# Weight steps as rows through DRAM instead of TensorE transposes, with all calls in another order

## Chip, core and metric

The kernel runs on one core of a Trainium2 chip. The metric is the device time of one execution in microseconds (us), lower is better; times of the whole kernel are medians of several runs.

## What is computed

The input x is 8 blocks of 128 x 512 (called tokens 0 to 7 here: each is a tile of 128 rows). For each tile the reference computes a linear layer with a low-rank mixture, then a layer norm, two linear layers whose inputs and weights are rounded to 8-bit steps, and adds x:

```
base = x @ W.T ; logits = x @ Wr.T + 5*onehot(id) ; gates = softmax of the top 2 of 8 experts
y    = base + 2 * sum_e gates[e] * (x @ A[e].T) @ B[e].T
h    = layernorm(y) * gamma + beta
h    = gelu(quant(h) @ quant(w1).T + b1)
out  = x + quant(h) @ quant(w3).T + b3
quant(v) = round(v / s) * s per row, s = max|v| / 127
```

The steps s of a weight belong to its rows, which are the columns of the product. The kernel multiplies integers and multiplies each column of the product by its weight step afterwards, so it needs the 512 steps of a weight as one row, present on all 128 partitions.

## The kernel before

All work is written out by hand as five instruction lists, one per engine; each engine runs its list strictly in order and waits on semaphores. SP issues all loads of x, the weights and the vectors first, and the stores of the results at the end. A call such as base(t, c) or largest(n, t) is one step for tile t; n is 0 for the first quantised layer (w1) and 1 for the second (w3).

TensorE: transpose_x(t) (L947) turns a tile; router(t) (L962) gives logits and low-rank parts; base(t, chunk) (L994) adds one of four chunks of x @ W.T in three passes, and lora(t) (L1003) closes the tile in bank_y and raises y_done. transpose_h(g) (L1010) turns the gated low-rank part of four tiles in bank_h. transpose_weight(n, half) (L1022), transpose_q(n, t) (L1048) and product(n, t) (L1063) serve the quantised layers.

VectorE: statistics(t) (L728) reads bank_y, normalise(t) (L746) writes ln; largest, step_of and inverse_of (L703 to L726) find the step of each row; rescale(n, t) (L761) multiplies a product by the row's step and by w_row[n]. For the weights, weight_amax(n, c) (L649) finds the largest value of each row, and weight_steps(n) (L655) turns these into w_step[n] and w_inv[n], both 128 x 4: weight row c*128 + p stands at partition p, column c.

ACT: high_x, high_W, high_h and router_part empty PSUM banks; round_weight(n, c) (L437) rounds a weight chunk with w_inv[n]; centre, round_q, integers, gelu and scale_token do one step of a tile each. GpSimd (POOL): router_sum, rstd_of, add_beta, add_b1, times_row, add_x and add_b3.

The row w_row[n] is made so: spread_steps(n) on TensorE (L1036) transposes each of the four columns of w_step[n], broadcast to 128 x 128, into bank_h, and copy_row(n) on ACT (L456) copies the bank to w_row[n]. bank_h is shared with transpose_h: spread_steps(0) waits for h_lo, spread_steps(1) for the first copy, transpose_h(1) for both copies. w_row[0] is read by rescale(0, t) from t = 0 on, w_row[1] by times_row(t) on POOL (L293) and, for the last four tiles, by rescale(1, t) and rescale_half on VectorE.

Of the kernel before, what the change touches and what calls it, by code (L numbers as in the profile page):

```python
# [33 lines left out]
P = 128  # L34
# [17 lines left out]
def program(nc, x, itok, W, Wr, A, B, gamma, beta, w1, b1, w3, b3, out):  # L52
# [7 lines left out]
    with ExitStack() as ctx:  # L60
# [3 lines left out]
        def sem(name):  # L64
            return ctx.enter_context(nc.semaphore(name))
# [113 lines left out]
        row_spread, row_copied = sem("row_spread"), sem("row_copied")  # L179
# [23 lines left out]

        block = ctx.enter_context(nc.Block())
# [7 lines left out]
        def _(sp):  # L212
# [43 lines left out]
        def _(pool):  # L256
# [36 lines left out]
            def times_row(t):  # L293

                s = t % OUT_BUFS
                if t == 0:
                    pool.wait_ge(row_copied, 2)
# [49 lines left out]
            add_b3(1)  # L347
            rstd_of(0)
            router_sum(4)
            rstd_of(1)  # L350
            add_beta(0)
            router_sum(5)
            router_sum(6)
            router_sum(7)
            bias_logits(1)
            add_beta(1)
            rstd_of(2)
            gate_h(1)
            add_beta(2)
            rstd_of(3)  # L360
            add_b3(2)
            add_beta(3)
            add_b1(0)
            add_b1(1)
            rstd_of(4)
            add_b1(2)
            add_b3(3)
            rstd_of(5)
            add_b3(4)
            add_b1(3)  # L370
            rstd_of(6)
            times_row(0)
# [14 lines left out]
        def _(act):  # L387
# [114 lines left out]
            high_x(1)  # L502
            high_x(2)
            router_part(0)
# [6 lines left out]
            high_W(2)  # L511
            high_W(3)
            router_part(3)
            exponential(0)
            high_x(5)
            high_B()
            high_h(0)
            high_x(6)
            high_x(7)
            round_weight(0, 0)  # L520
            router_part(4)
            round_weight(0, 1)
            copy_row(0)
            centre(0)
            centre(1)
            router_part(5)
            round_weight(0, 2)
            round_weight(0, 3)
            router_part(6)
            router_part(7)  # L530
            round_weight(1, 0)
            round_weight(1, 1)
            integer_weight(0, 0)
            exponential(1)
            round_q(0, 0)
            centre(2)
            copy_row(1)
            integers(0, 0)
            integer_weight(0, 1)
            round_q(0, 1)  # L540
            centre(3)
            round_weight(1, 2)
            round_weight(1, 3)
            high_h(1)
            integers(0, 1)
            gelu_table()
            round_q(0, 2)
            gelu(0)
            integers(0, 2)
            round_q(0, 3)  # L550
            integer_weight(1, 0)
            gelu(1)
            round_q(1, 0)
            gelu(2)
            integers(0, 3)
            integers(1, 0)
            round_q(0, 4)
            integers(0, 4)
            round_q(1, 1)
            integer_weight(1, 1)  # L560
            gelu(3)
            round_q(0, 5)
            round_q(1, 2)
# [5 lines left out]
            integers(1, 2)  # L569
            round_q(0, 6)  # L570
            scale_token(1)
            integers(1, 3)
            integers(0, 6)
            round_q(1, 4)
# [17 lines left out]
        def _(dve):  # L592
# [220 lines left out]
            weight_amax(0, 0)  # L813
            weight_amax(0, 1)
            low_x(4)
            low_W(1)
            low_W(2)
            sort_logits(0)
            differ(0)
            find(0)  # L820
            choose(0)
            gate(0)
            weight_amax(0, 2)
            low_W(3)
            weight_amax(0, 3)
            low_B()
            low_x(5)
            weight_steps(0)
            low_h(0)
            low_x(6)  # L830
            low_x(7)
            statistics(0)
            statistics(1)
            normalise(0)
            weight_amax(1, 0)
            normalise(1)
            weight_amax(1, 1)
            largest(0, 0)
            weight_amax(1, 2)
            weight_amax(1, 3)  # L840
            step_of(0, 0)
            weight_steps(1)
            largest(0, 1)
            sort_logits(1)
            find(1)
            inverse_of(0, 0)
            differ(1)
            choose(1)
            statistics(2)
            step_of(0, 1)  # L850
            gate(1)
            inverse_of(0, 1)
            normalise(2)
            statistics(3)
            largest(0, 2)
            normalise(3)
            rescale(0, 0)
            low_h(1)
            largest(0, 3)
            step_of(0, 2)  # L860
            step_of(0, 3)
            inverse_of(0, 2)
            rescale(0, 1)
            statistics(4)
            inverse_of(0, 3)
            centre(4)
            largest(1, 0)
            normalise(4)
            step_of(1, 0)
            rescale(0, 2)  # L870
            inverse_of(1, 0)
            largest(1, 1)
            largest(0, 4)
            step_of(0, 4)
            step_of(1, 1)
            statistics(5)
            inverse_of(0, 4)
            largest(1, 2)
            centre(5)
            inverse_of(1, 1)  # L880
            step_of(1, 2)
            normalise(5)
            rescale(0, 3)
            largest(0, 5)
            statistics(6)
            inverse_of(1, 2)
            step_of(0, 5)
            centre(6)
            inverse_of(0, 5)
# [8 lines left out]
            largest(1, 4)  # L898
            statistics(7)
            inverse_of(0, 6)  # L900
            centre(7)
            step_of(1, 4)
            normalise(7)
            inverse_of(1, 4)
# [31 lines left out]
        def _(pe):  # L936
# [171 lines left out]
            transpose_W(1)  # L1108
            transpose_x(4)
            transpose_W(2)  # L1110
            transpose_W(3)
            router(2)
            router(3)
            base(0, range(0, 1))
            router(4)
            transpose_x(5)
            base(1, range(0, 1))
            base(0, range(1, 2))
            transpose_B()
            base(1, range(1, 2))  # L1120
            base(0, range(2, 3))
            base(1, range(2, 3))
            transpose_x(6)
            transpose_h(0)
            base(0, range(3, 4))
            transpose_x(7)
            base(1, range(3, 4))
            lora(0)
            spread_steps(0)
            lora(1)  # L1130
            router(5)
            router(6)
            base(2, range(0, 1))
            router(7)
            base(2, range(1, 2))
            transpose_weight(0, 0)
            base(2, range(2, 3))
            base(3, range(0, 1))
            base(2, range(3, 4))
            base(3, range(1, 2))  # L1140
            lora(2)
            base(3, range(2, 3))
            spread_steps(1)
            transpose_q(0, 0)
            base(3, range(3, 4))
            transpose_weight(0, 1)
            lora(3)
            base(4, range(0, 1))
            transpose_h(1)
            base(4, range(1, 2))  # L1150
            transpose_q(0, 1)
            base(4, range(2, 3))
            product(0, 0)
            base(5, range(0, 1))
            base(4, range(3, 4))
            product(0, 1)
            lora(4)
# [3 lines left out]
            transpose_weight(1, 0)  # L1161
            product(0, 2)
            base(5, range(3, 4))
            base(6, range(0, 1))
            transpose_q(0, 3)
            lora(5)
            base(6, range(1, 2))
            transpose_q(1, 0)
            base(6, range(2, 3))
            product(0, 3)  # L1170
# [3 lines left out]
            transpose_weight(1, 1)  # L1174
# [8 lines left out]
            lora(7)  # L1183
            transpose_q(1, 2)
            product(1, 1)
            transpose_q(1, 3)
            product(0, 5)
            transpose_q(0, 6)
            product(1, 2)
            product(0, 6)  # L1190
            transpose_q(0, 7)
            transpose_q(1, 4)
            product(1, 3)
# [32 lines left out]
```

## Time and profile before

| | |
|---|---|
| median of 3 runs | 81.12 us (80.92 to 81.29) |
| the profiled execution | 81.37 us |
| its span, first to last instruction | 79.6 us |
| busy, share of the span | PE 89%, DVE 80%, ACT 66%, POOL 56% |
| granted TensorE clock, mean | 0.991 |
| DMA | 9223 packets, 9.02 MB |

In the profile PE is TensorE's matmuls, PEld its weight loads, DVE is VectorE, ACT ScalarE, POOL GpSimd, SP the queue of the DMA issues. A timeline row holds start, duration, engine, line, operation, output <- inputs with shapes, count, and in brackets the idle time before it with what ended it. Matmuls overlap, so what a step costs on TensorE is the distance from its start to the next start. Line 602 is a helper that all of VectorE's tensor_tensor calls share, L959 a helper of base and lora.

### The profile page before, as it was taken

What the parts mean: (1) busy time and instruction counts of PE and PEld (TensorE: products, weight loads), DVE (VectorE), ACT (ScalarE), POOL (GpSimd) and SP (SyncE); (2) the same over time, 40 slices, a digit from 0 to 9 for tenths busy, and PEclk for the clock granted to TensorE, in tenths of its full rate; (3) what the DMA queues carried; (4) which work ended last, traced back from release to release, by engine and by line L of the source; (5) the groups of instructions that cost most, each with busy time, mean ns of one, the idle gap of its engine ahead of it and who ended that gap; (6) DMA issues with size and microseconds to landing.
All of it is one profiled execution on the core that took longest, in us unless ns stands there. A gap on an engine that the chain in (4) does not pass through costs nothing. (4 is left out here: it accounts for less than half of the span.)

```text
span 79.6 us, 1434 instructions
## 1 busy us (share of the span) xinstructions
PE 70.4 (89%) x432; PEld 49.1 (62%) x432; DVE 63.8 (80%) x174; ACT 52.4 (66%) x92; POOL 44.2 (56%) x66
## 2 busy tenths in 40 slices
PE   2999699999999999998999999999999996948610
PEld 1357699998787987876856667757565424322400
DVE  3034809958999899997657989999899999999980
ACT  4207448814079791399999687758978999996300
POOL 4000022232970698509998582997319599799900
PEclk9999999999999999999999999999999999999996
DMA  2699999999999100000000000000000302034453
GB/s 15 149 314 406 399 388 133 156 235 267 254 303 389 38 4 0 0 0 8 0 0 0 4 0 0 0 4 0 8 0 0 132 0 109 27 132 154 185 187 132
DMA packets 9223, 9.02 MB, mean 113 GB/s; under 512 B 4856, under 2 KB 5112, under 8 KB 9216
## 3 DMA queue, kind: packets, MB, share of 16 engines
q1 hardware_dynamic: 9072, 8.93, 37.0%
q8 instruction: 3, 0.05, 0.3%
q14 instruction: 4, 0.03, 0.1%
q10 hardware_dynamic: 144, 0.00, 0.1%
HBM read 6.84 MB, written 2.10 MB: 112 GB/s over the span
## 5 line engine op out<-in xcount | busy, mean ns | idle before, releaser
L959 PE MATMUL bank_y<-WT_hi,xT_hi 128*128 128x512 f32 x32 | 14.7, 460 | 0.0
L959 PE MATMUL bank_y<-WT_hi,xT_lo 128*128 128x512 f32 x32 | 12.7, 395 | 0.0
L959 PE MATMUL bank_y<-WT_lo,xT_hi 128*128 128x512 f32 x32 | 12.5, 391 | 0.0
L313 POOL TENSOR_TENSOR lh<-h_part 128x136 f32<-128x136 f32 x8 | 3.8, 477 | 13.1 <-ACT h_part L408 13.0
L476 ACT ACTIVATE qT<-bank_q 128x512 bf16<-128x512 int16 x16 | 9.3, 592 | 2.4 <-PE bank_q L1059 2.3
L1079 PE MATMUL bank_z<-wqT,qT 128*128 128x512 bf16 x40 | 10.2, 380 | 0.0
L269 POOL TENSOR_TENSOR x_sb<-x_sb,b_b 128x512 f32<-128x512 f32 x8 | 10.1, 1280 | 0.0
L971 PE MATMUL bank_z<-RT_w,xT_hi 128*128 128x272 f32 x32 | 8.0, 334 | 0.6 <-DVE RT_w L602 0.6
L1059 PE MATMUL bank_q<-ident,q_mg 128*128 128x128 bf16 x64 | 6.1, 221 | 2.5 <-ACT q_mg L467 1.4
L1059 PEld LDWEIGHTS bank_q<-ident,q_mg 128*128 128x128 bf16 x64 | 3.7, 98 | 7.2 <-ACT q_mg L467 4.3
L602 DVE TENSOR_TENSOR xT_lo<-bank_t,xT_hi 128x512 fp32r<-128x512 f32 x8 | 5.3, 684 | 3.0 <-ACT xT_hi L400 3.0
L400 ACT CAST xT_hi<-bank_t 128x512 fp32r<-128x512 f32 x8 | 4.6, 591 | 4.6 <-PE bank_t L953 4.5
L973 PE MATMUL bank_z<-RT_w,xT_lo 128*128 128x136 f32 x32 | 7.2, 226 | 0.0
L301 POOL TENSOR_TENSOR o_sb<-z2s,w_row 128x512 f32<-128x512 f32 x4 | 5.1, 1280 | 3.7 <-ACT z2s L497 3.7
L440 ACT ACTIVATE wq_mg<-wq_sb,w_inv 128x512 f32<-128x512 f32 x8 | 5.5, 720 | 2.5 <-DVE w_inv L659 2.5
L291 POOL TENSOR_TENSOR pre<-z1s,b_b 128x512 f32<-128x512 f32 x4 | 5.1, 1286 | 3.3 <-DVE z1s L772 3.3
L959 PEld LDWEIGHTS bank_y<-WT_hi,xT_hi 128*128 128x128 f32 x32 | 6.0, 189 | 1.3 <-issue 0.2
L959 PEld LDWEIGHTS bank_y<-WT_hi,xT_lo 128*128 128x128 f32 x32 | 6.0, 188 | 1.4
L732 DVE BATCH_NORM_STATS2 stats<-bank_y 128x6 f32<-128x512 f32 x8 | 5.6, 696 | 1.3 <-PE bank_y L959 1.3
L971 PEld LDWEIGHTS bank_z<-RT_w,xT_hi 128*128 128x128 f32 x32 | 6.0, 188 | 1.0 <-issue 0.8
L467 ACT ACTIVATE q_mg<-act,inv 128x512 f32<-128x512 f32 x8 | 5.7, 719 | 1.1 <-DVE inv L726 1.1
L959 PEld LDWEIGHTS bank_y<-WT_lo,xT_hi 128*128 128x128 f32 x32 | 6.1, 190 | 0.6
(110 smaller groups left out, 176.5 us busy)
## 6 DMA issues: line engine op xcount, KB each, us to landing
x_sb<-in_x SPq DMA_DIRECT2D x8, 256.0 KB, 5.1
wq_sb<-in_L_ffn_w SPq DMA_DIRECT2D x8, 256.0 KB, 6.4
out<-o_sb SPq DMA_DIRECT2D x7, 256.0 KB, 2.0
W_sb<-in_L_cond_W SPq DMA_DIRECT2D x4, 256.0 KB, 5.2
b_b<-in_L_ffn_b SPq DMA_DIRECT2D x2, 256.0 KB, 6.3
A_sb<-in_L_cond_A SPq DMA_DIRECT2D x1, 256.0 KB, 4.2
B_sb<-in_L_cond_B SPq DMA_DIRECT2D x4, 64.0 KB, 6.0
gamma_b<-in_L_ffn_gamma SPq DMA_DIRECT2D x1, 256.0 KB, 7.3
```

The lines of the kernel that those rows point to most:

```text
L269: nc.gpsimd.tensor_tensor(x_sb[:, t, :], x_sb[:, t, :], b3_b[:], ALU.add).then_inc(xb_done, 1)
L291: nc.gpsimd.tensor_tensor(pre[:, s, :], z1s[:, s, :], b1_b[:], ALU.add).then_inc(pre_done, 1)
L440: nc.scalar.activation(wq_mg[n][:, c, :], wq_sb[n][:, c, :], ACT.Copy, bias=MAGIC, scale=w_inv[n][:, c:c + 1]).then_inc(w_rounded, 1)
L467: nc.scalar.activation(q_mg[n][:, s, :], (ln, act1)[n][:, s, :], ACT.Copy, bias=MAGIC, scale=inv[n][:, s:s + 1]).then_inc(rounded[n], 1)
L476: nc.scalar.activation(qT[n][:, s, :, :], bank_q[n][:, 0:D].rearrange("p (c n) -> p c n", c=C), ACT.Copy, bias=-float(OFFSET)).then_inc(q_ ...
L602: return nc.vector.tensor_tensor(o, a, b, op)
L732: link(nc.vector.bn_stats(stats[:, s, :], bank_y[s][:]))
L959: last = nc.tensor.matmul(dst, lhsT=left[a], rhs=right[b], start=start and k == 0, stop=stop and k == 2)
L971: nc.tensor.matmul(bank_z[t % 2][:, 0:2 * RT], lhsT=xT_hi[:, t, c, :], rhs=RT_w[:, c, :, :].rearrange("p k n -> p (k n)"), start=c == 0, s ...
L973: last = nc.tensor.matmul(bank_z[t % 2][:, 0:RT], lhsT=xT_lo[:, t, c, :], rhs=RT_hi[:, c, :], start=False, stop=c == C - 1)
L1059: last = nc.tensor.transpose(bank_q[n][:, c * P:(c + 1) * P].bitcast(BF16), low16(q_mg[n][:, t % 2, c * P:(c + 1) * P]), ident16[:])
L1079: last = nc.tensor.matmul(bank_of(n, t)[:], lhsT=qT[n][:, t % 2, c, :], rhs=wqT[n][:, c, :], start=c == 0, stop=c == C - 1)
```

## The change

The transposes and the copies for w_row are gone. SP, after its last load, waits for the steps of each weight, writes them to a DRAM tensor in the order of the columns, waits for that, and loads the row back, broadcast to all partitions. Who waited for row_copied now waits for rows_in[n]; transpose_h(1) waits for low_h(0).

```diff
+        steps_out = [sem("steps_out1"), sem("steps_out3")]
+        rows_in = [sem("rows_in1"), sem("rows_in3")]
+        steps_dram = nc.dram_tensor("w_steps", (2, C, P), F32, kind="Internal").ap()
...
+            for n in range(2):
+                sp.wait_ge(w_stepped, n + 1)
+                with nc.allow_non_contiguous_dma(reason="512 steps in the order of the columns"):
+                    sp.dma_start(steps_dram[n].rearrange("c p -> p c"), w_step[n][:]).then_inc(steps_out[n], 16)
+                sp.wait_ge(steps_out[n], 16)
+                sp.dma_start(w_row[n][:], steps_dram[n].rearrange("c p -> (c p)").partition_broadcast(P)).then_inc(rows_in[n], 16)
             for t in range(LAST):
...
-            def copy_row(n):
-
-                act.wait_ge(row_spread, n + 1)
-                nc.scalar.copy(w_row[n][:], bank_h).then_inc(row_copied, 1)
...
                 if t == (0, T - TAIL2)[n]:
-                    dve.wait_ge(row_copied, n + 1)
+                    dve.wait_ge(rows_in[n], 16)
...
                 else:
-                    pe.wait_ge(row_copied, 2)
+                    pe.wait_ge(h_lo, 1)
                 pe.wait_ge(gated, g + 1)
...
-            def spread_steps(n):
-
-                pe.wait_ge(w_stepped, n + 1)
-                if n == 0:
-                    pe.wait_ge(h_lo, 1)
-                else:
-                    pe.wait_ge(row_copied, 1)
-                for c in range(C):
-                    last = nc.tensor.transpose(bank_h[:, c * P:(c + 1) * P], w_step[n][:, c:c + 1].to_broadcast([P, P]),
-                                               ident[:])
-                last.then_inc(row_spread, 1)
```

Besides, the calls of TensorE, VectorE, ACT and POOL stand in another order. The places that matter below:

- TensorE up to lora(0), before: x(4), W(2), W(3), router(2), router(3), base(0,0), router(4), x(5), base(1,0), base(0,1), B, base(1,1), base(0,2), base(1,2), x(6), h(0), base(0,3), x(7), base(1,3), lora(0). After: router(2), x(4), router(3), x(5), W(2), base(0,0), base(1,0), base(0,1), W(3), router(4), base(1,1), B, base(0,2), h(0), x(6), base(0,3), base(1,2), lora(0), x(7), base(1,3).
- TensorE around lora(3), after: base(3,3), base(4,0), transpose_q(0,1), lora(3), base(4,1), product(0,0), base(4,2), transpose_h(1), base(4,3), product(0,1), base(5,0), lora(4), base(5,1), transpose_q(0,2), base(5,2), transpose_weight(1,0). Up to lora(7) both lists hold the same calls but for the two spread_steps.
- VectorE, after: statistics(0), weight_steps(0), normalise(0), low_x(7), statistics(1) (before, weight_steps(0) stood ahead of low_h(0)). weight_steps(1), which stood ahead of sort_logits(1), now stands behind rescale(0,0); sort_logits(1) stands ahead of statistics(2), find(1) and choose(1) behind it.
- ACT, after: high_h(1), round_weight(1,0), round_weight(1,1), gelu(0), round_q(0,2), round_weight(1,2), round_weight(1,3), gelu(1), where before the first two of them stood ahead of integer_weight(0,0).
- POOL, after: add_beta(t) directly behind rstd_of(t) for tiles 0 to 2, add_beta(1) ahead of router_sum(6) and router_sum(7); add_b3(1) and the later ones further back.
- From lora(7) on VectorE's list differs in inverse_of(0, 6) and a swap of step_of(1, 4), only.

## Rows read from the trace of the kernel before

**Rows 1.** The page: busy us, share of the span, instructions, by engine.
```profile
PE 70.4 (89%) x432; PEld 49.1 (62%) x432; DVE 63.8 (80%) x174; ACT 52.4 (66%) x92; POOL 44.2 (56%) x66
```

**Rows 2.** The page: busy tenths in 40 slices of 1.99 us.
```profile
PE   2999699999999999998999999999999996948610
...
DVE  3034809958999899997657989999899999999980
...
DMA  2699999999999100000000000000000302034453
```

**Rows 3.** Windows: length, busy of PE, PEld, DVE, ACT, POOL, clock, DMA share, GB/s.
```profile
25.00:42.00 17.00, 16.75 (x108) 13.32 (x106) 14.21 (x46) 13.33 (x24) 11.90 (x22) 1.00 0.07 24
42.00:61.00 19.00, 19.00 (x113) 12.37 (x112) 18.02 (x45) 15.02 (x25) 12.32 (x15) 1.00 0.01 2
61.00:78.00 17.00, 11.87 (x77) 5.46 (x76) 15.40 (x35) 12.22 (x22) 12.98 (x12) 1.00 0.30 113
```

**Rows 4.** Timeline of PE: both spread_steps with what follows, and lora(7)'s last pass.
```profile
25.03 0.60 PE L1044 MATMUL bank_q<-ident,w_step 128*128 128x128 f32 x4
25.38 0.48 PE L959 MATMUL bank_y<-BT_hi,hT_hi 128*128 128x512 f32 x1
...
35.27 0.60 PE L1044 MATMUL bank_q<-ident,w_step 128*128 128x128 f32 x4
36.12 0.40 PE L1059 MATMUL bank_q<-ident,q_mg 128*128 128x128 bf16 x4 [0.25 <-ACT q_mg L467]
...
60.74 0.40 PE L959 MATMUL bank_y<-BT_hi,hT_lo 128*128 128x512 f32 x1
```

**Rows 5.** Timelines of PE, PEld: a base chunk, transpose_q, lora; then transpose_x(6).
```profile
48.70 0.40 PE L959 MATMUL bank_y<-WT_hi,xT_hi 128*128 128x512 f32 x1
...
49.39 0.40 PE L1059 MATMUL bank_q<-ident,q_mg 128*128 128x128 bf16 x4
49.60 0.48 PE L959 MATMUL bank_y<-BT_hi,hT_hi 128*128 128x512 f32 x1
...
21.21 0.31 PEld L953 LDWEIGHTS bank_t<-ident,x_sb 128*128 128x128 f32 x3 [0.40 <-DMA x_sb<-in_x]
```

**Rows 6.** Timeline of DVE: weight_steps(1), statistics(3), rescale(0, 0), statistics(7), last addition.
```profile
31.73 1.14 DVE L658 TENSOR_SCALAR w_step<-w_amax 128x4 f32<-128x4 f32 x1
32.90 0.18 DVE L659 RECIPROCAL w_inv<-w_step 128x4 f32<-128x4 f32 x1
...
38.52 0.70 DVE L732 BATCH_NORM_STATS2 stats<-bank_y 128x6 f32<-128x512 f32 x1 [0.99 <-PE bank_y L959]
...
42.29 0.75 DVE L772 SCALAR_TENSOR_TENSOR z1s<-bank_z,step,w_row 128x512 f32<-128x512 f32 x1 [1.09 <-PE bank_z L1079]
...
61.18 0.70 DVE L732 BATCH_NORM_STATS2 stats<-bank_y 128x6 f32<-128x512 f32 x1 [0.19 <-PE bank_y L959]
...
76.80 0.41 DVE L602 TENSOR_TENSOR o_sb<-bank_y,x_sb 128x256 f32<-128x256 f32 x1
```

**Rows 7.** Timeline of ACT: both copies of a row, and round_weight(1, 0) and (1, 1).
```profile
25.66 0.59 ACT L459 COPY w_row<-bank_q 128x512 f32<-128x512 f32 x1
...
33.12 1.34 ACT L440 ACTIVATE wq_mg<-wq_sb,w_inv 128x512 f32<-128x512 f32 x2 [2.48 <-DVE w_inv L659]
...
36.54 0.59 ACT L459 COPY w_row<-bank_q 128x512 f32<-128x512 f32 x1
```

**Rows 8.** The page: DMA issues, KB each, median us from issue to landing.
```profile
out<-o_sb SPq DMA_DIRECT2D x7, 256.0 KB, 2.0
...
b_b<-in_L_ffn_b SPq DMA_DIRECT2D x2, 256.0 KB, 6.3
...
B_sb<-in_L_cond_B SPq DMA_DIRECT2D x4, 64.0 KB, 6.0
```

**Rows 9.** Waits of SP: us in total, times, longest.
```profile
SPq L245 <- POOL o_sb L308: 49.9, 4, 41.0
```

**Rows 10.** Timeline of POOL: times_row(0).
```profile
59.33 1.29 POOL L301 TENSOR_TENSOR o_sb<-z2s,w_row 128x512 f32<-128x512 f32 x1 [2.66 <-ACT z2s L497]
```

More of the change, by code:

```diff
@@ L568, in _ @@
             round_q(1, 3)
-            integers(1, 2)
             round_q(0, 6)
             scale_token(1)
+            integers(1, 2)
+            round_q(1, 4)
+            integers(0, 6)
             integers(1, 3)
-            integers(0, 6)
-            round_q(1, 4)
             scale_token(2)
@@ L813, in _ @@
             weight_amax(0, 0)
+            low_W(1)
             weight_amax(0, 1)
             low_x(4)
-            low_W(1)
-            low_W(2)
[L818 to L823, printed above, removed]
+            sort_logits(0)
+            find(0)
+            differ(0)
+            choose(0)
+            weight_amax(0, 2)
+            gate(0)
+            low_W(2)
+            low_x(5)
             low_W(3)
+            low_B()
@@ L825, in _ @@
+            low_h(0)
             weight_amax(0, 3)
-            low_B()
-            low_x(5)
+            low_x(6)
+            statistics(0)
             weight_steps(0)
-            low_h(0)
-            low_x(6)
+            normalise(0)
             low_x(7)
-            statistics(0)
             statistics(1)
-            normalise(0)
+            largest(0, 0)
+            step_of(0, 0)
+            normalise(1)
+            inverse_of(0, 0)
             weight_amax(1, 0)
-            normalise(1)
@@ L837, in _ @@
             weight_amax(1, 1)
-            largest(0, 0)
+            largest(0, 1)
+            step_of(0, 1)
+            sort_logits(1)
+            differ(1)
+            inverse_of(0, 1)
+            statistics(2)
+            find(1)
+            choose(1)
+            normalise(2)
+            gate(1)
+            largest(0, 2)
             weight_amax(1, 2)
+            statistics(3)
+            step_of(0, 2)
             weight_amax(1, 3)
-            step_of(0, 0)
+            rescale(0, 0)
@@ L842, in _ @@
             weight_steps(1)
[L843 to L855, printed above, removed]
+            inverse_of(0, 2)
             normalise(3)
-            rescale(0, 0)
             low_h(1)
+            rescale(0, 1)
+            largest(1, 0)
@@ L859, in _ @@
+            statistics(4)
+            step_of(1, 0)
             largest(0, 3)
-            step_of(0, 2)
+            inverse_of(1, 0)
+            centre(4)
+            largest(1, 1)
             step_of(0, 3)
-            inverse_of(0, 2)
-            rescale(0, 1)
-            statistics(4)
+            step_of(1, 1)
+            normalise(4)
             inverse_of(0, 3)
[L866 to L869, printed above, removed]
+            inverse_of(1, 1)
@@ L1108, in _ @@
             transpose_W(1)
+            router(2)
             transpose_x(4)
+            router(3)
+            transpose_x(5)
             transpose_W(2)
-            transpose_W(3)
-            router(2)
-            router(3)
             base(0, range(0, 1))
-            router(4)
-            transpose_x(5)
             base(1, range(0, 1))
             base(0, range(1, 2))
+            transpose_W(3)
+            router(4)
+            base(1, range(1, 2))
             transpose_B()
-            base(1, range(1, 2))
             base(0, range(2, 3))
+            transpose_h(0)
+            transpose_x(6)
+            base(0, range(3, 4))
             base(1, range(2, 3))
-            transpose_x(6)
-            transpose_h(0)
-            base(0, range(3, 4))
+            lora(0)
             transpose_x(7)
             base(1, range(3, 4))
-            lora(0)
-            spread_steps(0)
+            router(5)
             lora(1)
-            router(5)
+            base(2, range(0, 1))
             router(6)
-            base(2, range(0, 1))
+            base(2, range(1, 2))
             router(7)
-            base(2, range(1, 2))
-            transpose_weight(0, 0)
             base(2, range(2, 3))
@@ L1139, in _ @@
             base(2, range(3, 4))
+            transpose_q(0, 0)
+            lora(2)
             base(3, range(1, 2))
-            lora(2)
+            transpose_weight(0, 0)
             base(3, range(2, 3))
-            spread_steps(1)
-            transpose_q(0, 0)
+            transpose_weight(0, 1)
             base(3, range(3, 4))
-            transpose_weight(0, 1)
+            base(4, range(0, 1))
+            transpose_q(0, 1)
             lora(3)
-            base(4, range(0, 1))
+            base(4, range(1, 2))
+            product(0, 0)
+            base(4, range(2, 3))
             transpose_h(1)
[L1150 to L1154, printed above, removed]
             base(4, range(3, 4))
             product(0, 1)
+            base(5, range(0, 1))
             lora(4)
@@ L1161, in _ @@
             transpose_weight(1, 0)
+            base(5, range(3, 4))
             product(0, 2)
-            base(5, range(3, 4))
+            lora(5)
             base(6, range(0, 1))
             transpose_q(0, 3)
-            lora(5)
+            transpose_weight(1, 1)
             base(6, range(1, 2))
+            product(0, 3)
+            base(6, range(2, 3))
             transpose_q(1, 0)
-            base(6, range(2, 3))
-            product(0, 3)
             base(6, range(3, 4))
@@ L1183, in _ @@
             lora(7)
+            product(1, 1)
             transpose_q(1, 2)
-            product(1, 1)
-            transpose_q(1, 3)
             product(0, 5)
             transpose_q(0, 6)
+            transpose_q(1, 3)
             product(1, 2)
```

106 lines of the change are left out of this document (49 added, 57 removed).

## The prediction

> **What bounds the kernel now.** I read the page first, then a table by windows, then each engine's timeline, and last the rows of the single steps that the change touches. The page gives TensorE 89% and VectorE as the engines with most work [rows 1]; the slices show that this is an average over stages: TensorE is full until about 60 us, VectorE is ragged until about 42 us and full after it, and the DMA engines carry the loads until slice 14 (26 us) and then nothing until the results go out [rows 2]. The windows put numbers on it: from 25 to 42 us TensorE is busy 16.75 of 17 us and VectorE 14.21; from 42 to 61 us they are busy 19.00 and 18.02 of 19; from 61 to 78 us VectorE still has 15.40 us of work and TensorE 11.87 [rows 3]. The handover is at 61.18 us: VectorE's statistics of the last token wait only 0.19 us for lora(7), which TensorE has just ended [rows 4, 6]. After that VectorE has no hole of any size until its last addition at 76.80 us, and the last output follows. So the end is: TensorE dense up to lora(7), then 16.0 us of VectorE. And both are nearly the bound at once: VectorE, too, arrives at 61.18 - 0.19 = 60.99 us. A gain on TensorE alone is worth 0.19 us; the rest must come out of VectorE's own holes, which are waits for TensorE: 0.99 us for lora(3) and 1.09 us for product(0, 0) [rows 6].
>
> **The parts, and their costs.**
>
> *TensorE.* Both calls of spread_steps go, four transposes each. The first starts at 25.03 and the next matmul at 25.38: 0.35 us. The second, at 35.27, is taken at the same price: 0.70 us together, all of it in the dense stretch [rows 4]. Behind the second stands a hole of 0.25 us before transpose_q(0, 0), which waited for ACT's round_q(0, 0); in the new order that transpose comes later relative to its input than before, and I count 0.2 us of it as gained. Sum 0.9 us. Everything else ahead of lora(7) is the same set of calls in another order: a base chunk costs 49.39 - 48.70 = 0.69 us and transpose_q 49.60 - 49.39 = 0.21 us wherever they stand [rows 5].
>
> *ACT.* Both copy_row calls go, 0.59 us each [rows 7]. The first is hidden, since ACT stands idle 2.48 us before 33.12 [rows 7]. The second (36.54 us) held back integers(0, 0) by half a microsecond, but product(0, 0) was then due only at 41 us by TensorE's own order. Direct worth: nothing. The cover is ACT's idle time; without it this would be worth up to 1.2 us.
>
> *The waits on bank_h.* transpose_h(1) waited for the second copy, now for low_h(0), long done; it can go earlier, nothing more.
>
> *SP and the DMA queue.* SP gets, for each weight, a wait for its steps, a write of 512 single elements to DRAM, a wait for its landing, and a broadcast load of 256 KB. What is queued behind on SP is the stores of the results, and SP stood idle there for 41 us at a stretch [rows 9]; the loads are all issued before. No row shows a write of 4-byte pieces. From below: the output stores land in 2.0 us; from above: the B_sb loads, 1024 pieces of 64 B each and twice as many pieces as here, in 6.0 us amid full queues [rows 8]. The broadcast: 2.0 us (the same size of data into an idle queue) to 6.3 us (b_b, amid the loads) [rows 8]. With 0.4 us of issue for each, a row takes 4.8 to 13.1 us. I take about 5, because the queues are empty from 26 us on [rows 2]. Row 0 starts when weight_steps(0) is done, by my layout below at 26.0 us, so it lands at 31 (at worst 39) and is first needed by rescale(0, 0) at 39.7. Row 1 starts at 41.7 and lands at 46.5 (at worst 55); times_row(0), its first user, ran at 59.33 [rows 10] and will run near 58. Cost zero, under a cover of 0.6 us in the worst case of row 0, and beyond it one for one.
>
> The 512 pieces deserve a word, since a rule speaks against them. The Trainium skill, "DMA: Bandwidth & Descriptors" (Rules for kernel authors), says that a strided last dimension becomes one descriptor per element, and that a transpose by a plain DMA with a rearranged pattern is 19 times slower than the hardware's. The trace has no such write; the B_sb rows [rows 8] are the nearest. If the factor fell on the 2.0 us landing, the write would take 38 us, row 0 would come at about 66 us instead of 31, and rescale(0, 0) would stand still for 26 us: about 107 us in all.
>
> *The new order, laid out by hand.* I set the calls of the new lists one behind another, with the spacings of [rows 4 to 7] and the waits of the code. (a) Up to 15 us nothing gains: x(5) is transposed earlier, W(3) later. (b) The router of tokens 2 and 3 moves ahead, so the first gates come sooner; transpose_h(0) now stands ahead of transpose_x(6), whose input lands only at 21.2 us [rows 5], so that wait is partly kept. lora(0) ends at 23.7 us. (c) VectorE runs statistics(0) at 23.9 and weight_steps(0) at 24.7. That step costs 1.14 us and 0.18 us of reciprocal for four columns [rows 6], and now stands ahead of normalise(0), which ends at 26.7; base(2) waits for it 0.5 us on TensorE. This is given back from (b). (d) VectorE gets lora(3) at 38.4 us, where it was 38.52 [rows 6]; but base(4)'s first chunk and transpose_q(0, 1), 0.9 us plus a changeover of 0.1, are then already done: TensorE is 1.1 us ahead. (e) product(0, 0) ends at 39.6 us and rescale(0, 0) starts at 39.7 instead of 42.29: VectorE's hole of 1.09 us goes [rows 6]. New holes of about 0.6 us come before sort_logits(1) (POOL's add_beta(1) now precedes its router sums) and before largest(0, 2). Net, VectorE is 0.5 us ahead at 43 us. (f) weight_steps(1) moves behind rescale(0, 0): 40.4 to 41.7 instead of 31.73 to 33.1. The four round_weight(1) calls, two other ACT calls between them (six in all at 0.6 to 0.7, as 1.34 for two of them [rows 7]), end at 45.5 us; TensorE reaches transpose_weight(1, 0), which needs all four, at 45.4. Cost 0 to 0.1, without any slack. (g) From 45 to 60 us neither engine stops for long: VectorE's waits of some 0.5 us for TensorE go with TensorE's lead, and both reach statistics(7) at 60.1 us, 1.1 us sooner than 61.18. (h) The 16 us after it hold the same VectorE calls in nearly the same order; nothing gains or loses. So 1.1 us, of which I take 1.0 because a layout without small waits always flatters.
>
> **The sum.** The profiled execution took 81.37 us (its span of 79.6 and 1.8 around it), 0.25 above the median of 81.12. 81.37 - 1.0 = 80.4 on that scale; against the median, 80.1, which I predict.
>
> **The rivals.**
> 1. *Everything fits* (0.12). All of VectorE's large holes go (0.99 + 1.09) and no new ones come: 81.12 - 2.1 = 79.0 us. For it: 2.8 us of VectorE's time between 25 and 42 us is idle [rows 3]. Against: points (c) and (e), where my layout finds new holes.
> 2. *VectorE is the bound anyway* (0.18). The holes only change places; TensorE's 0.9 us turns into a hole on TensorE, and the gain is the 0.19 us at the handover: 80.9, between 80.7 and 81.5. For it: VectorE arrives at the handover only 0.19 us early [rows 6].
> 3. *The late steps of w3* (0.11, slower). Point (f) has no slack. If VectorE ends weight_steps(1) at 42.7 instead of 41.7, transpose_weight(1, 0) holds TensorE, which works strictly in order, for 1.0 us, and with it lora(5) and all behind: the gain is gone. At 43.7 us the time is 82.1. It decides from 42.7 on. For it: the 9 us of VectorE work newly ahead of that step each have a wait on another engine. Against: ACT can do two of the four while it waits for nothing else.
> 4. *The row comes late* (0.04, slower). Row 0 later than 39.7 us; each microsecond later is a microsecond more. At 15 us for a row, 26 + 15 = 41 and the time 81.4; the rule's 107 us is in here, with 0.01. For it: no row shows such a write. Against: the B_sb loads, each with twice the pieces, took 6.0 us under full queues.
>
> **How the numbers follow.** The forecast has 0.55: 80.1 us, between 79.4 and 80.7. A measurement of this kernel can tell about 0.5% from no change: 0.4 us, so faster is below 80.7 and slower above 81.5. Faster: 0.55 + 0.12 = 0.67. Same: 0.18. Slower: 0.11 + 0.04 = 0.15. The range takes the forecast, rival 1 to its value of 79.0 and rival 2 nearly whole: 79.0 to 81.4, leaving out rivals 3 and 4 and a little at either side.
>
> **What would show it.** No L1044 and L459 groups. TensorE's last lora matmul near 59.7 instead of 60.74; statistics(7) at 60.1 with a hole under 0.4 us; then 16.0 us to VectorE's last addition. rescale(0, 0) at 39.7 and not released by a DMA; both writes landing in 2 to 4 us and both broadcasts in 2 to 3. No hole on TensorE ahead of transpose_weight(1, 0). If TensorE shows a hole of over 0.5 us there, rival 3; if rescale(0, 0) is released by the DMA, rival 4; if lora(7) is a microsecond early and statistics(7) isn't, rival 2. A stretch after 61 us longer than 16.2 would be a thing that I haven't seen at all.

## The result, and the profile after

| | before | changed |
|---|---|---|
| median of 8 runs each | 81.21 us | 80.75 us |
| ratio, 95% interval | | 0.994 (0.991 to 0.997) |
| the same kernel again, with other runs of before (31) | 81.21 us | 80.58 us, 0.9905 (0.986 to 0.995) |
| profiled execution, span | 81.37 us, 79.6 | 80.49 us, 78.7 |

The kernel is faster by 0.6% (by 0.9% in the second comparison), and not by the 1.3% that I had forecast: 0.5 to 0.6 us instead of 1.0. The profiled pair shows 0.9 us, more than the medians. A small part of that, 0.13 us, lies in its first microseconds: the moment at which router(0) can start differs from one profile to the next (8.13 to 8.97 us in those of this study), with no pattern by kernel. So from here on distances in the profiles are taken from router(0)'s first matmul. Ratios here and below leave out the executions in the chip's slower state.

The page of the changed kernel, the parts that answer to [rows 1, 2, 8]:

```profile
PE 68.7 (87%) x424; PEld 47.4 (60%) x424; DVE 63.3 (80%) x174; ACT 51.4 (65%) x90; POOL 44.2 (56%) x66
...
PE   2979699997999999999999999999999987948610
...
DVE  4034539869878688699999998999999999999980
...
DMA  0589999977999201010411010002100303304443
...
w_row<-w_steps SPq DMA_DIRECT2D x2, 256.0 KB, 4.2
```

TensorE has lost its eight transposes, and its busy time is 1.7 us less; the two row loads stand in the DMA line in slices 20 and 28, at about 38 and 54 us. Its timeline, with the anchor (router(0)'s first matmul), the one larger hole ahead of lora(7), transpose_x(6), and lora(7)'s end [rows 4]:

```profile
8.53 0.36 PE L973 MATMUL bank_z<-RT_w,xT_hi 128*128 128x272 f32 x1 [0.65 <-DVE RT_w L604]
...
19.85 0.63 PE L992 MATMUL bank_q<-ident,B_sb 128*128 128x128 f32 x4 [0.58 <-DVE WT_lo L604]
...
21.45 0.62 PE L955 MATMUL bank_t<-ident,x_sb 128*128 128x128 f32 x4
...
45.72 0.62 PE L1033 MATMUL bank_t<-ident,wq_mg 128*128 128x128 bf16 x8
...
59.89 0.40 PE L961 MATMUL bank_y<-BT_hi,hT_lo 128*128 128x512 f32 x1
```

And the timeline of VectorE [rows 6]:

```profile
17.73 0.69 DVE L654 TENSOR_REDUCE w_amax<-wq_sb 128x1 f32<-128x512 f32 x1 [0.70 <-DMA wq_sb<-in_L_ffn_w]
...
24.20 0.70 DVE L734 BATCH_NORM_STATS2 stats<-bank_y 128x6 f32<-128x512 f32 x1
...
25.03 0.14 DVE L660 TENSOR_SCALAR w_step<-w_amax 128x4 f32<-128x4 f32 x1
...
39.16 0.68 DVE L734 BATCH_NORM_STATS2 stats<-bank_y 128x6 f32<-128x512 f32 x1
...
40.61 0.74 DVE L774 SCALAR_TENSOR_TENSOR z1s<-bank_z,step,w_row 128x512 f32<-128x512 f32 x1
41.27 0.16 DVE L660 TENSOR_SCALAR w_step<-w_amax 128x4 f32<-128x4 f32 x1
...
60.33 0.70 DVE L734 BATCH_NORM_STATS2 stats<-bank_y 128x6 f32<-128x512 f32 x1
...
75.94 0.41 DVE L604 TENSOR_TENSOR o_sb<-bank_y,x_sb 128x256 f32<-128x256 f32 x1
```

The same places in the kernel before: the anchor, weight_amax(0, 2), which is the third of four chunks of w1, and weight_steps(0):

```profile
8.66 0.36 PE L971 MATMUL bank_z<-RT_w,xT_hi 128*128 128x272 f32 x1 [0.62 <-DVE RT_w L602]
...
19.22 0.68 DVE L652 TENSOR_REDUCE w_amax<-wq_sb 128x1 f32<-128x512 f32 x1
...
22.20 1.18 DVE L658 TENSOR_SCALAR w_step<-w_amax 128x4 f32<-128x4 f32 x1
```

Three things are to be seen. VectorE has a new hole of 0.70 us, a wait for a load, and TensorE's hole of 0.58 us two microseconds later hangs on it. The two large holes of before (0.99 and 1.09 us) are gone. And weight_steps takes 0.14 and 0.16 us where it took 1.18 and 1.14. From router(0) to statistics(7) it is 51.80 us, before 61.18 - 8.66 = 52.52; the end follows 15.6 us after that in both. From the anchor to the last addition it is 67.41 us, and 67.51 in the second profile of the changed kernel, against 68.14: 0.68 us on the mean, near the 0.5 and 0.6 us of the medians.

### The profile page after: what moved, and what is told of

It is laid out like the page before. It is cut to its first block and busy times, and to the rows that moved or that the text cites. A ratio compares the mean times of both kernels' runs of the same rounds, so it can differ in the third digit from the quotient of the medians.

```text
span 78.7 us, 1418 instructions
## 1 busy us (share of the span) xinstructions
PE 68.7 (87%) x424; PEld 47.4 (60%) x424; DVE 63.3 (80%) x174; ACT 51.4 (65%) x90; POOL 44.2 (56%) x66
## 3 DMA queue, kind: packets, MB, share of 16 engines
q1 hardware_dynamic: 10416, 9.46, 38.3%
## 5 line engine op out<-in xcount | busy, mean ns | idle before, releaser
L322 POOL TENSOR_TENSOR lh<-h_part 128x136 f32<-128x136 f32 x8 | 3.8, 478 | 11.7 <-ACT h_part L417 11.7
L471 ACT ACTIVATE q_mg<-ln,inv 128x512 f32<-128x512 f32 x8 | 5.7, 717 | 1.6 <-DVE inv L728 1.6
L346 POOL TENSOR_TENSOR ln<-beta_b,ln 128x512 f32<-128x512 f32 x4 | 5.2, 1292 | 2.4 <-DVE ln L760 2.4
L1069 PEld LDWEIGHTS bank_z<-wqT,qT 128*128 128x128 bf16 x40 | 3.2, 98 | 5.1 <-issue 1.6
L975 PEld LDWEIGHTS bank_z<-RT_w,xT_lo 128*128 128x128 f32 x32 | 6.1, 191 | 0.1
```

The lines of the kernel that those rows point to most:

```text
L346: nc.gpsimd.tensor_tensor(ln[:, s, :], beta_b[:], ln[:, s, :], ALU.subtract).then_inc(beta_added, 1)
L471: nc.scalar.activation(q_mg[n][:, s, :], (ln, act1)[n][:, s, :], ACT.Copy, bias=MAGIC, scale=inv[n][:, s:s + 1]).then_inc(rounded[n], 1)
L975: last = nc.tensor.matmul(bank_z[t % 2][:, 0:RT], lhsT=xT_lo[:, t, c, :], rhs=RT_hi[:, c, :], start=False, stop=c == C - 1)
L1069: last = nc.tensor.matmul(bank_of(n, t)[:], lhsT=qT[n][:, t % 2, c, :], rhs=wqT[n][:, c, :], start=c == 0, stop=c == C - 1)
```

## The experiments

All distances are in us, out of each run's own timelines. The columns "statistics(7)" and "last addition" count from router(0)'s first matmul. "w1 hole" is VectorE's wait before weight_amax(0, 2); "x(6) hole" is the wait of TensorE's weight loads before transpose_x(6). "tail" is the distance from the first matmul of transpose_x(6) to the last addition; it is given for the runs in the new order only, since before has that transpose at another place among its calls. pieces16 has only two timed runs.

| run | w1 hole | x(6) hole | statistics(7) | last addition | tail | ratio to before |
|---|---|---|---|---|---|---|
| before | none | 0.40 | 52.52 | 68.14 | | |
| changed | 0.70 | none | 51.80 | 67.41 | 54.49 | 0.994 (0.991 to 0.997) |
| change_again | 0.79 | none | 51.89 | 67.51 | 54.50 | 0.9905 (0.986 to 0.995) |
| route | none | none | 52.51 | 68.14 | | 0.999 (0.996 to 1.002) |
| order_te | 0.36 | none | 51.83 | 67.45 | 54.85 | 0.993 (0.990 to 0.997) |
| nowrite | 0.52 | none | 51.58 | 67.20 | 54.47 | 0.991 (0.988 to 0.994) |
| pieces16 | 0.19 | 0.28 | 51.50 | 67.12 | 54.50 | 0.989 (0.982 to 0.995) |
| spaced | 0.51 | none | 51.57 | 67.18 | 54.47 | 0.991 (0.987 to 0.995) |
| ws_cols | none | none | 51.51 | 67.50 | | 0.993 (0.989 to 0.996) |
| amax_back | none | 0.55 | 51.60 | 67.22 | 54.57 | 0.983 (0.979 to 0.987) |
| amax_back_again | none | 0.80 | 51.79 | 67.41 | 54.53 | 0.988 (0.984 to 0.992) |
| gate_first | 0.24 | none | 51.85 | 67.47 | 55.03 | 0.995 (0.992 to 0.999) |
| amax_gate | none | none | 51.58 | 67.21 | 55.03 | 0.992 (0.989 to 0.996) |
| te_back | none | 0.71 | 52.06 | 67.67 | 54.87 | 0.991 (0.988 to 0.995) |
| w1_first | none | none | 51.00 | 66.62 | 54.47 | 0.987 (0.983 to 0.992) |
| x6_first | none | none | 50.99 | 66.61 | 54.47 | 0.981 (0.977 to 0.985) |

The tail sorts the runs. Wherever the row goes through DRAM, or is replaced by a load, and gate(1) stands where the change put it, it is 54.47 to 54.57 us, so what separates those runs lies ahead of transpose_x(6), where the loads are waited for. With the row made on TensorE it is 54.85 and 54.87, with gate(1) moved 55.03 twice.

### Route and order apart

route is the kernel before, orders and all, with the row through DRAM. order_te is the changed kernel with the row made on TensorE and ACT:

```diff
             lora(1)
+            spread_steps(0)
             base(2, range(0, 1))
...
             base(5, range(1, 2))
+            spread_steps(1)
             transpose_q(0, 2)
```

> The old order with the row through DRAM. weight_steps(0) is done at 23.6 us; with the 15 us that the first row took in the changed kernel it lands near 39 to 40 us, ahead of rescale(0, 0) at 41.6; lora(3) comes 0.70 us earlier. Theory R: nearly all of the gain, ratio 0.991 to 0.995. Theory L with the order as the source of the gain: VectorE's list is the old one, and of the 0.70 us only what shrinks its two holes reaches the end: ratio 0.995 to 1.000.

> The new order with the row still made on TensorE and ACT: spread_steps(0) stands behind lora(1), where TensorE waited 0.3 us for the first normalise, spread_steps(1) behind base(5, 1); no DMA write, no extra loads. Theory L (the late row holds the changed kernel back): TensorE pays 0.35 us once and next to nothing for the first call, so it loses at most 0.4 us and wins back what the late row costs; ratio to the kernel before 0.990 to 0.995, as fast as the change or faster. Theory R (the freed TensorE time is the gain, the order gives little): 0.70 us more work ahead of lora(7), ratio 0.999 to 1.003.

> The changed kernel itself, beside the other three on the same chip. Ratio 0.994 (0.991 to 0.997). Its write lands some 10 us after its issue again, and the second of its rows 3 us or less ahead of times_row(0).

Theory R falls: the route alone gives nothing (68.14 both). By the whole time the order alone gives what the change gives, but that is in part luck of the loads. order_te's third chunk of w1 landed early, so its hole is 0.36 us and not 0.70 or 0.79; from transpose_x(6) on it needs 75.68 - 20.83 = 54.85 us, against 54.49 and 54.50 in the two profiles of the change.

```profile
17.09 0.69 DVE L652 TENSOR_REDUCE w_amax<-wq_sb 128x1 f32<-128x512 f32 x1 [0.36 <-DMA wq_sb<-in_L_ffn_w]
...
20.83 0.62 PE L953 MATMUL bank_t<-ident,x_sb 128*128 128x128 f32 x4
...
75.68 0.42 DVE L602 TENSOR_TENSOR o_sb<-bank_y,x_sb 128x256 f32<-128x256 f32 x1
```

So the route is worth nothing in the old order and about 0.35 us in the new one: it needs the order to be worth anything. The medians of order_te and of the change don't tell the two apart. What became of TensorE's 0.70 us in the old order is seen in route's timeline of PE: three holes of together 1.46 us, where before had one of 0.25.

```profile
23.97 0.50 PE L961 MATMUL bank_y<-BT_hi,hT_hi 128*128 128x512 f32 x1 [0.33 <-DVE hT_lo L604]
...
27.90 0.47 PE L961 MATMUL bank_y<-WT_hi,xT_hi 128*128 128x512 f32 x1 [0.42 <-DVE ln L760]
...
35.88 0.40 PE L1049 MATMUL bank_q<-ident,q_mg 128*128 128x128 bf16 x4 [0.71 <-ACT q_mg L471]
```

All three wait, directly or through ACT, for VectorE. So in the old order VectorE's work sets the pace of that stretch.

### Is the row late?

```diff
                 sp.wait_ge(w_stepped, n + 1)
-                with nc.allow_non_contiguous_dma(reason="512 steps in the order of the columns"):
-                    sp.dma_start(steps_dram[n].rearrange("c p -> p c"), w_step[n][:]).then_inc(steps_out[n], 16)
-                sp.wait_ge(steps_out[n], 16)
-                sp.dma_start(w_row[n][:], steps_dram[n].rearrange("c p -> (c p)").partition_broadcast(P)).then_inc(rows_in[n], 16)
+                sp.dma_start(w_row[n][:], b3.partition_broadcast(P)).then_inc(rows_in[n], 16)
```

> The changed kernel without the write to DRAM and without the wait for it: behind the same wait for w_stepped the row load reads b3 instead, so the products are multiplied by wrong values, and the time is that of a row that is 10 us early. Theory L: rescale(0, 0) never waits for its row and nothing else is slowed by the 512 pieces: 0.3 to 0.5 us faster than the changed kernel, ratio to before 0.987 to 0.991. Rival: the row is never waited for (the profile shows no such hole), so ratio 0.994 as the changed kernel.

Its products are multiplied by b3 in place of the weight steps. It came out 0.2 to 0.3 us shorter from the anchor, but the row isn't the reason. Its loads landed earlier relative to router(0), so the w1 hole is 0.52 instead of 0.70 us. Counted from the end of that hole, statistics(7) comes at the same distance: 60.33 - 17.73 = 42.60 in the changed kernel, 60.19 - 17.59 = 42.60 in its second profile, 60.55 - 17.98 = 42.57 here. So Theory L falls: no one waited for a row. But in this profile it was close. The row load of w1 was issued at 37.09 us, as SP's timeline shows, and landed 3.3 us later, at 40.4; rescale(0, 0) began at 40.61. (The two row loads took 3.3 and 5.0 us; with 5.0 it would have landed at 42.1, behind its reader.) In the second profile the load was issued at 34.98 us, and rescale(0, 0) began at 40.46.

```profile
25.40 0.38 SPq L246 DMA_DIRECT2D w_steps<-w_step  x1
37.09 0.33 SPq L248 DMA_DIRECT2D w_row<-w_steps  x1
41.67 0.37 SPq L246 DMA_DIRECT2D w_steps<-w_step  x1
51.24 0.32 SPq L248 DMA_DIRECT2D w_row<-w_steps  x1
```

### What makes the write slow

SP waits 11.3 and 9.2 us for the writes of 2 KB each; over all runs with this write its waits are 7.1 to 11.3 us. pieces16 writes each partition's four steps as one piece of 16 bytes; spaced writes 512 elements again, but 512 bytes apart, and then loads the row from b3:

```diff
-                    sp.dma_start(steps_dram[n].rearrange("c p -> p c"), w_step[n][:]).then_inc(steps_out[n], 16)
+                    sp.dma_start(steps_dram[n, :, :, 0].rearrange("c p -> p c"), w_step[n][:]).then_inc(steps_out[n], 16)
```

> The changed kernel with each partition's four steps written as one piece of 16 bytes, 128 pieces in place of 512; the row then stands in the wrong order, so the products are scaled wrongly. Theory N (the time to landing is in the number of small writes to DRAM): SP waits some 9 to 11 us for each write in the changed kernel, here 3 to 5. Rival (a fixed delay of a DRAM write behind the loads): 8 us or more again. The whole kernel's time stays, since no one waits for the rows.

> The changed kernel with the 512 elements written 512 bytes apart, and the row then loaded from b3, so the products are scaled wrongly. Theory A (neighbouring 4-byte pieces fall into the same lines of DRAM and wait for one another): SP waits 2 to 4 us for each write instead of 9 to 11. Theory N: 9 us or more, as in the changed kernel. The whole time stays.

SP's waits (us in total, times, longest) and then the DMA queues (packets, MB, share), of the changed kernel:

```profile
SPq L248 <- DMA w_steps<-w_step: 20.5, 2, 11.3
```

```profile
q14 instruction: 4, 0.03, 0.8%
```

and of spaced:

```profile
SPq L248 <- DMA w_steps<-w_step: 3.1, 2, 1.7
```

```profile
q14 instruction: 5, 0.03, 0.1%
```

Theory N falls, and Theory A foretold this: the same 512 pieces of 4 bytes land in 2.0 us (issue and wait) when they lie apart. What costs 8 to 10 us here is that 4-byte pieces lie side by side, and not their number alone. pieces16, whose pieces of 16 bytes lie side by side too, takes as little as spaced (3.1 us of waiting for both), so the size of a piece matters as well. That pieces in the same line of DRAM wait for one another is argued and not shown. In the runs with this write the loads of instructions take longer too: 0.8% of the DMA engines' time for four packets here, 0.3 to 0.6% in the other runs with it, 0.1% in every run without. No engine was seen to stand for that.

### The microsecond in weight_steps

VectorE's 128x4 step took 1.14 us in the kernel before and 0.14 in the changed one. The timeline of before around it, both engines:

```profile
31.55 1.30 POOL L337 TENSOR_TENSOR ln<-beta_b,ln 128x512 f32<-128x512 f32 x1
31.61 0.14 DVE L717 TENSOR_SCALAR step<-amax 128x1 f32<-128x1 f32 x1
```

Then comes the step at 31.73 [rows 6]: it ends at 32.87, POOL's addition at 32.85. The changed kernel has the same on another operation:

```profile
36.49 1.28 POOL L346 TENSOR_TENSOR ln<-beta_b,ln 128x512 f32<-128x512 f32 x1 [0.93 <-DVE ln L760]
36.61 0.18 DVE L700 RECIPROCAL rden<-den 128x4 f32<-128x4 f32 x1
36.71 1.12 DVE L604 TENSOR_TENSOR both<-hot,second 128x32 f32<-128x32 f32 x1
```

36.71 + 1.12 = 37.83; POOL ends at 37.77. ws_cols is the kernel before with the step column by column:

```diff
-                link(nc.vector.tensor_scalar(w_step[n][:], w_amax[n][:], 1.0 / QMAX, SCALE_MIN, ALU.mult, ALU.max))
+                for c in range(C):
+                    ins = nc.vector.tensor_scalar(w_step[n][:, c:c + 1], w_amax[n][:, c:c + 1], 1.0 / QMAX, SCALE_MIN,
+                                                  ALU.mult, ALU.max)
+                link(ins)
```

> The kernel before with weight_steps(n) as four operations of one column instead of one of four. Theory P (VectorE's 128x4 step waits until POOL's addition ends, since both its reads and POOL's go to a port that one of them holds for a whole instruction): the single columns, like step_of, don't wait; about 0.4 us instead of 1.14 and 1.18, and VectorE's next calls start 0.8 us earlier; ratio to before 0.993 to 1.000, depending on what is late next. Rival F (the microsecond is a property of the instruction, a fetch of code or its four columns): the first of the four takes 1.1 us again, ratio 1.000 or over.

Its timelines:

```profile
21.09 2.53 POOL L269 TENSOR_TENSOR x_sb<-x_sb,b_b 128x512 f32<-128x512 f32 x2
...
22.46 0.33 DVE L659 TENSOR_SCALAR w_step<-w_amax 128x1 f32<-128x1 f32 x4
```

Four columns in 0.33 us in the midst of POOL's additions: Theory P holds, Rival F falls. This small edit to the old order gives 0.7%, about as much as the whole change. At statistics(7) it is even 1.0 us ahead of before (51.51 against 52.52); at the last addition 0.64 are left, as VectorE then has a new hole of 0.29 us at 65.01. The Trainium skill, "SBUF — State Buffer" (SBUF: two separate sides), says that VectorE and GpSimd share a pair of ports under an exclusive lock: between a GpSimd operation that reads SBUF and a VectorE operation in a 2-port mode or with two SBUF inputs, the one that starts first has the pair for its whole length, and the other blocks. The trace agrees: the step with four columns and the addition of two SBUF tiles began after POOL's addition and last to its end, within 0.02 to 0.06 us; the single columns don't, and neither does the reciprocal of four columns above (0.18 us). Which mode each operation ran in, no row shows.

gate_first moves gate(1) ahead of normalise(2), out of POOL's way; amax_gate does that and the edit of the next section:

> The changed kernel with gate(1) ahead of normalise(2), so its third operation no longer falls into POOL's add_beta(2). Theory P: 0.16 us instead of 1.12 for it, and VectorE 0.8 us ahead at statistics(3); of that reaches lora(7) what TensorE was waiting for, which was little, and rescale(0, 0) may now wait for its row (landing at 40.4 us): 0.0 to 0.4 us, ratio to before 0.988 to 0.994. Theory F: the microsecond stays, ratio 0.992 to 0.994.

The addition takes 0.16 us, as Theory P says, and yet half a microsecond is lost: the tail is 55.03 us in both runs, against 54.5. POOL's add_beta(2) can't start before normalise(2), which now comes later, and largest(0, 2) waits for it.

```profile
35.26 0.16 DVE L604 TENSOR_TENSOR both<-hot,second 128x32 f32<-128x32 f32 x1
...
36.47 0.47 PE L961 MATMUL bank_y<-WT_hi,xT_hi 128*128 128x512 f32 x1 [0.45 <-DVE ln L760]
...
37.71 0.69 DVE L713 TENSOR_REDUCE amax<-ln 128x1 f32<-128x512 f32 x1 [1.39 <-POOL ln L346]
```

In the changed order the microsecond lay in the time in which POOL's addition had to be waited for anyway. Whether the changed order would gain from the addition being made short without moving it, as ws_cols does for the old one, no run tried.

### The hole before weight_amax(0, 2)

```diff
             choose(0)
-            weight_amax(0, 2)
             gate(0)
...
             low_W(3)
+            weight_amax(0, 2)
             low_B()
```

> The changed kernel with weight_amax(0, 2) behind low_W(3), no longer ahead of gate(0). Theory W (the new order lost what I had given it by asking for the third chunk of w1 0.7 us before that load had landed; VectorE's hole of 0.70 us and TensorE's of 0.58 ahead of transpose_B follow from it): both holes go, gates come 0.7 us earlier, statistics(7) 0.3 to 0.6 us earlier after router(0); ratio to before 0.985 to 0.990. Rival: transpose_x(6) then waits for its load instead, and nothing is won: 0.992 to 0.994.

> Both edits. If TensorE bounds up to lora(7), the second edit adds nothing to the first: as amax_back. If VectorE does, they add up, down to 0.982, unless rescale(0, 0) stands still for its row: the steps of w1 come 0.5 us earlier, the write takes 9 to 12 us, so the row lands at about 39.5 us, where VectorE would be at 39.0: a hole of 0 to 1 us released by the DMA.

> amax_back once more, beside te_back. From router(0) to VectorE's last addition 67.2 us again; ratio to before 0.983 to 0.990. If the 0.983 of the first time was partly its loads landing early, the ratio comes out at 0.988 and the 67.2 us stay.

Of Theory W the first half came and the second only partly: VectorE's hole is gone, and TensorE then waits for the next load:

```profile
20.99 0.66 PE L955 MATMUL bank_t<-ident,x_sb 128*128 128x128 f32 x4 [0.32 <-DMA x_sb<-in_x]
```

The matmul row has 0.32 us of this wait, the weight loads in front of it 0.55. amax_gate, beside amax_back on the same chip, is 0.75 us slower by the medians (80.69 against 79.94 us), with intervals that don't meet: its 67.21 is as good as amax_back's 67.22 only because its profile has no wait for x(6), and the moved gate(1) costs as much as that wait. te_back is order_te with this edit:

> The new order with the row made on TensorE and ACT (as order_te) and weight_amax(0, 2) behind low_W(3) (as amax_back). Theory W with TensorE as the bound up to lora(7): spread_steps(0) falls into TensorE's hole ahead of base(2), spread_steps(1) costs its 0.35 us, so statistics(7) comes 0.3 to 0.4 us later after router(0) than in amax_back: from router(0) to VectorE's last addition 67.5 to 67.6 us instead of 67.22. Theory V (VectorE bounds, TensorE's time is free): 67.2 us, as amax_back.

Both wait for x(6), so they compare from there: 76.30 - 21.43 = 54.87 us to the last addition in te_back, 54.57 and 54.53 in the two profiles of amax_back. That is 0.3 us for the row's way on TensorE in the new order, as in order_te. spread_steps(1) takes 45.19 - 44.75 = 0.44 us there, while spread_steps(0) lies in a wait ahead of base(2) that is there anyway. TensorE's time isn't free in the new order, and Theory V falls. The run doesn't separate the transposes from the two copies on ACT, which come back with them.

The last two runs take the waits away on SP's side. w1_first leaves every engine's list of the changed kernel as it is and loads all of w1 ahead of B; x6_first is amax_back with this:

```diff
+            load_x(6)
+            load_x(7)
             load_quantised(0, w1, range(C // 2, C))
             sp.dma_start(b3_b[:], b3.partition_broadcast(P)).then_inc(b3_in, 16)
-            load_x(6)
-            load_x(7)
```

> The changed kernel, every engine's list as it is, but the second half of w1 loaded ahead of the four B_sb loads. Theory W: VectorE's hole before weight_amax(0, 2) and TensorE's of 0.58 to 0.68 us go; B then lands 1.3 us later, at some 15 to 16 us, ahead of transpose_B at 19.3: statistics(7) 51.5 us after router(0), where the change has 51.80 and 51.89, last addition 67.1. Against W: it stays at 51.8 and 67.45.

> amax_back with the loads of x(6) and x(7) issued ahead of the second half of w1. In amax_back TensorE waits 0.32 and 0.57 us for x(6) ahead of transpose_x(6). Theory W (the load landings in this stretch are what holds the new order back): the wait goes, statistics(7) comes 51.2 to 51.5 us after router(0) instead of 51.60 and 51.79, router(0) to the last addition 66.9 to 67.1 us, ratio to before 0.980 to 0.987. Rival: VectorE takes over at once (0.81 us for the first rstd, 0.55 for the second stay): 51.5 and 67.1, no more.

The timelines of x6_first:

```profile
8.34 0.36 PE L973 MATMUL bank_z<-RT_w,xT_hi 128*128 128x272 f32 x1 [0.66 <-DVE RT_w L604]
...
20.48 0.60 PE L955 MATMUL bank_t<-ident,x_sb 128*128 128x128 f32 x4
...
59.33 0.70 DVE L734 BATCH_NORM_STATS2 stats<-bank_y 128x6 f32<-128x512 f32 x1
...
74.95 0.41 DVE L604 TENSOR_TENSOR o_sb<-bank_y,x_sb 128x256 f32<-128x256 f32 x1
```

Both give 51.0 us to statistics(7), by different edits, where Theory W asked for 51.2 to 51.5 in x6_first and 51.5 in w1_first. From router(0) to transpose_x(6) both need 12.1 us, where the changed kernel needs 21.45 - 8.53 = 12.92 and 13.01 in its two profiles; behind it all four are alike (tail). So the whole cost of the waits lies ahead of x(6). (In w1_first router(0) itself began late, at 8.97, so the load of x(6) was there in time; it might wait in another execution.) x6_first, at 79.71 us and a ratio of 0.981, is faster than both kernels; its interval lies clear below that of the change.

## Why the prediction was wrong, and where it was right

The sign was right and the size wrong: 1.0 us forecast, 0.5 and 0.6 measured by the medians, 0.7 by the profiles. That 80.75 us lies within the range of 79.0 to 81.4 says little, as the range takes in the kernel before.

- **The failed step is (b).** I let the router and the gates of the first four tiles move ahead and set VectorE's calls one behind another, without asking when the load of each weight_amax had landed. weight_amax(0, 2) started at 19.22 us before, and VectorE now reached it at 17.73 - 0.70 = 17.03, ahead of its load. My layout gave 60.1 - 8.66 = 51.4 us from the anchor to statistics(7); the changed kernel has 51.80 and 51.89, and 51.0 with this wait and the one for x(6) taken away. The waits cost 0.8 to 0.9 us (51.80 and 51.89 less 51.0). I did list the one for x(6), which in the changed kernel is hidden behind the first. Without the waits the change gives 1.5 us at statistics(7), more than the 1.1 of my layout: the other steps were, in sum, 0.4 us better than laid out, and made up for half of the miss.
- **A term that was mis-sized the other way.** In (c) and (f) I priced weight_steps at 1.14 + 0.18 us wherever it stands. The 1.14 were 0.14 and 0.16: the microsecond belonged to POOL's neighbouring addition. The microsecond missing there made up for the late start of (b): normalise(0) was done at about 26.9 us, where (c) has 26.7. It came back in gate(1) (1.12 us for the addition), and statistics(3) started at 39.16 us, where (d) has 38.4.
- **The write was mis-sized.** My bounds for a row were 4.8 to 13.1 us, taken at 5; it took 15.0 (25.4 to 40.4). The upper row, B_sb's 64-byte pieces, was a load, and a load doesn't show what neighbouring small writes do. It cost nothing, by a margin of 0.2 us where I had counted 8. In the second profile the row was there earlier. The 38 us that I had worked out with the factor of 19 did not come: the writes took 11.7 and 9.6 us (37.09 - 25.40, 51.24 - 41.67), 5 to 6 times the 2 us of the spaced one. No run has the hardware's transpose, with which the rule compares. That rival 4 stayed away was in part luck: weight_steps(0) was done sooner and rescale(0, 0) came later than laid out. (By my own sum the rule's time is 80.1 + 26 = 106 us, not 107.)
- **TensorE's 0.9 us** as a gain: in the old order 0.0, as rival 2 said in kind; in the new one 0.3 to 0.4 us of it.
- **Right:** product and transposes of (d), TensorE's side: lora(3) left TensorE at 38.3 us as laid out; the hole of (e) went, though at 40.61 instead of 39.7 us, and of its two new holes of 0.6 us one came, with 0.40, before sort_logits(1), while largest(0, 2) at 37.97 has none; (f) has no slack and no hole (45.72 against 45.4), so rival 3 did not come; (h), 15.6 us, unchanged; and both engines meet at the handover, 0.4 us later than said if counted from router(0).

## What to carry over

When an order is changed, write beside every moved call the landing time of its load; a call that moves ahead of its load takes its whole queue with it, and the wait shows up on another engine. Before a duration is carried to a new place, look at what the neighbour on the shared port did while it was measured: here an operation seven times as long as its like was a wait. And where small changes are compared, count from the first instruction that no longer hangs on the loads: from router(0) equal kernels still differ here by how long they wait for w1 and x(6), from transpose_x(6) on they agree within 0.1 us.

## What the runs showed of the hardware

A write to DRAM of 512 neighbouring 4-byte pieces landed in 7.5 to 11.7 us, the same 512 at distances of 512 bytes in 2.0 us, and 128 neighbouring pieces of 16 bytes in about 1.9. And a VectorE operation of four columns took 1.18 us instead of 0.14, for a reason that stands on another engine. The Trainium skill, "DMA: Bandwidth & Descriptors" (Anatomy of one DMA — SWDGE (gpsimd) path), puts the fixed cost of a DMA issued from GpSimd at about 2.0 us. The spaced write, issued from SP, landed in 2.0 us as well.
